# Gate and up matmuls of 11 of 16 blocks as seven block products instead of eight

### What does this kernel compute?

```python
x = x + attention(layernorm(x))      # 1024 wide, the top 32 scores of each query kept
z = layernorm(x)

def _weight_quant(w):                # every weight becomes -1, 0 or 1 times one number
    scale = 1.0 / jnp.clip(jnp.mean(jnp.abs(w)), 1e-05)
    return jnp.clip(jnp.round(w * scale), -1.0, 1.0) / scale
def _act_quant(x):                   # every token: integers -128..127 times its own number
    scale = 127.0 / jnp.clip(jnp.max(jnp.abs(x), axis=-1, keepdims=True), 1e-05)
    return jnp.clip(jnp.round(x * scale), -128.0, 127.0) / scale
def _bitlinear(x, w):
    return jnp.einsum('bsi,oi->bso', _act_quant(x), _weight_quant(w))

gate = silu(_bitlinear(z, w_gate))   # 1024 -> 4096
up = _bitlinear(z, w_up)             # 1024 -> 4096
y = x + _bitlinear(gate * up, w_down)  # 4096 -> 1024
```

### Which lines change?

Group 0 and the first quarter of group 1 (two `oc` steps) stay as they were. The other 11 blocks (4 token tiles by 1024 outputs, "units") compute gate and up each in a "round" by Strassen's scheme: the 512 tokens, the 1024 inputs and the 1024 outputs are halved, and seven products of sums of blocks, of two tiles (`p`) each, take the place of eight. The four quarters of the result for both `p` fill all of PSUM.

- GpSimd forms five sums of weight blocks for each of eight matrix quarters, four bytes at a time as 32-bit integers, through scratch memory. So that no byte goes negative, an offset of 2 or 4 is added to gate and up weights; `ncon` and `nbg` take it back per token, from row sums that VectorE now takes beside the rounding (two halves of 512 in place of one instruction of 1024).
- VectorE forms five sums of activation blocks for each group and `p`.
- In a round, products 2, 5 and 1 start on empty banks. ScalarE copies the first two, negated, to SBUF; their sum is formed by VectorE in group 1 and by GpSimd in groups 2 and 3. VectorE adds sums to what PSUM holds and writes the "seeds" back into PSUM, where products 7 and 6 accumulate on them.
- Weights come by 154 loads of 256 KB into a ring of eight, issued by SyncE, in place of 512 KB loads.

```diff
+UNITS = [(1, q) for q in range(1, 4)] + [(g, q) for g in (2, 3) for q in range(4)]
+GRP_UNITS = {g: [u for u, (gg, q) in enumerate(UNITS) if gg == g] for g in (1, 2, 3)}
...
+PRODUCTS = (2, 5, 1, 4, 3, 7, 6)
+QUAD_PRODUCT = {"21": 4, "12": 3, "11": 7, "22": 6}
+QUADS = [(qd, p) for qd in ("21", "12", "11", "22") for p in range(2)]
...
+R_POOL = 2 * GRP_UNITS[2][0]
+def round_order(r):
+    u = r // 2
+    if r % 2 == 0 and UNITS[u][0] >= 2 and UNITS[u][1] == 0:
+        return [(m, p) for p in range(2) for m in PRODUCTS[:3]] + [(m, p) for m in PRODUCTS[3:] for p in range(2)]
+    return [(m, p) for m in PRODUCTS for p in range(2)]
...
+    def quad(qd, p):
+        return psD[quad_tile(qd, p)][:, 512 * (int(qd[1]) - 1):512 * int(qd[1])]
+    def s_sum(g, p, k):
+        m = 3 * p + k
+        return qx[:, 4 * (g - 1) + m // 2, 4 * (m % 2):4 * (m % 2) + 4, :]
+    def act_block(g, qd, p):
+        hk = int(qd[1]) - 1
+        return qx[:, 4 * g + quad_tile(qd, p), 4 * hk:4 * hk + 4, :]
+    def stationary(g, m, p):
+        return {1: lambda: s_sum(g, p, 2), 2: lambda: s_sum(g, p, 0), 3: lambda: act_block(g, "11", p),
+                4: lambda: act_block(g, "22", p), 5: lambda: s_sum(g, p, 1),
+                6: lambda: act_block(g, "21", p), 7: lambda: act_block(g, "12", p)}[m]()
...
+            def quads_load(s):
+                w, q = s % 2, (1, 2, 3, 0)[s // 2]
+                if s:
+                    e.wait_ge(d_cs[0], 16 * s)
+                else:
+                    e.wait_ge(p_t, PST["p", 15, 1] + 1)
+                    for j in range(4):
+                        e.wait_ge(d_f8[j], 16 * 8)
+                e.dma_start(out=cq[:, 0:4, :], in_=scr_t[w][4 * q:4 * q + 4].rearrange("a p x -> p a x")
+                            ).then_inc(d_ql, 16)
+            def quads_combine(s):
+                w, q = s % 2, (1, 2, 3, 0)[s // 2]
+                b11, b21, b12, b22, c3, c4 = (cq[:, i, :].bitcast(I32) for i in range(6))
+                e.wait_ge(d_ql, 16 * (s + 1))
+                if s:
+                    e.wait_ge(d_cs[1], 16 * s)
+                e.tensor_tensor(out=c3, in0=b12, in1=b22, op=ALU.subtract).then_inc(g_cb, 1)
+                e.tensor_tensor(out=c4, in0=b21, in1=b11, op=ALU.subtract).then_inc(g_cb, 1)
+                e.wait_ge(g_cb, 5 * s + 2)
+                e.dma_start(out=scr_c[w][q, 3:5].rearrange("a p x -> p a x"), in_=cq[:, 4:6, :]
+                            ).then_inc(d_cs[1], 16)
+                e.tensor_tensor(out=b21, in0=b21, in1=b22, op=ALU.add).then_inc(g_cb, 1)
+                e.tensor_tensor(out=b12, in0=b12, in1=b11, op=ALU.add).then_inc(g_cb, 1)
+                e.tensor_tensor(out=b11, in0=b11, in1=b22, op=ALU.add).then_inc(g_cb, 1)
+                e.wait_ge(g_cb, 5 * s + 5)
+                e.dma_start(out=scr_c[w][q, 0:3].rearrange("a p x -> p a x"), in_=cq[:, 0:3, :]
+                            ).then_inc(d_cs[0], 16)
...
+            def n_sum(r):
+                for p in range(2):
+                    e.wait_ge(a_n2, 2 * (r - R_POOL) + p + 1)
+                    e.wait_ge(a_n5, 2 * r + p + 1)
+                    e.tensor_tensor(out=n5b[p][:], in0=n5b[p][:], in1=sg[p][:], op=ALU.add
+                                    ).then_inc(g_n, 1)
...
+            def ring_load(n):
+                r, k = divmod(n, 7)
+                g, q = UNITS[r // 2]
+                if n < N_RING:
+                    e.wait_ge(p_u, 36 if n < 4 else 40)
+                else:
+                    r1, k1 = divmod(n - N_RING, 7)
+                    e.wait_ge(p_s, product_no(r1, PRODUCTS[k1], 1))
+                if n == 0:
+                    for j in range(2):
+                        e.wait_ge(d_cs[j], 16 * 6)
+                elif n == 14 * GRP_UNITS[2][0]:
+                    for j in range(2):
+                        e.wait_ge(d_cs[j], 16 * 8)
+                w = r % 2
+                m = PRODUCTS[k]
+                if m == 2:
+                    src = scr_t[w][4 * q]
+                elif m == 5:
+                    src = scr_t[w][4 * q + 3]
+                else:
+                    src = scr_c[w][q, {1: 0, 7: 1, 6: 2, 3: 3, 4: 4}[m]]
+                e.dma_start(out=ring[n % N_RING], in_=src).then_inc(d_rg[n % N_RING], 16)
...
+                    if g <= 2:
+                        e.wait_ge(v_g, 8 * GRP_UNITS[g + 1][-1] + (5, 7, 6, 8)[cc])
...
+            def products(r):
+                u, w = divmod(r, 2)
+                g, q = UNITS[u]
+                head = w == 0 and u == GRP_UNITS[g][0]
+                if r == 0:
+                    e.wait_ge(a_t, len(PST))
+                    e.wait_ge(d_rg[0], 16)
+                    e.matmul(quad("22", 0), qx[:, 4, 0, :], ring[0][:, 0:512], start=True, stop=True,
+                             skip_group_check=True)
+                for m, p in round_order(r):
+                    n = 7 * r + PRODUCTS.index(m)
+                    if p == 0:
+                        e.wait_ge(d_rg[n % N_RING], 16 * (n // N_RING + 1))
+                    if head and m not in (3, 4):
+                        e.wait_ge(v_ss, 10 * (g - 1) + 2 * (2, 5, 1, 7, 6).index(m) + p + 1)
+                    if m in (2, 5, 1):
+                        qd = {2: "21", 5: "12", 1: "11"}[m]
+                        i = QUADS.index((qd, p))
+                        if r == 0:
+                            if p == 0:
+                                e.wait_ge(v_x2, NT)
+                            elif m == 5:
+                                e.wait_ge(v_h, 39)
+                            else:
+                                e.wait_ge(a_sg, 40)
+                        elif head:
+                            e.wait_ge(v_y, 4 * (g - 2) + quad_tile(qd, p) + 1)
+                        elif w == 1:
+                            e.wait_ge(a_si, 8 * u + i + 1)
+                        else:
+                            e.wait_ge(v_g, 8 * (u - 1) + i + 1)
+                    elif m == 4:
+                        if r < R_POOL:
+                            e.wait_ge(v_n, 2 * r + p + 1)
+                        else:
+                            e.wait_ge(a_n2, 2 * (r - R_POOL) + p + 1)
+                    elif m == 3:
+                        e.wait_ge(a_n5, 2 * r + p + 1)
+                    elif m == 7:
+                        e.wait_ge(v_sd11, 2 * r + p + 1)
+                    else:
+                        e.wait_ge(v_sd22, 2 * r + p + 1)
+                    at = stationary(g, m, p)
+                    qd = {2: "21", 5: "12", 1: "11", 4: "21", 3: "12", 7: "11", 6: "22"}[m]
+                    for ic in range(4):
+                        mm = e.matmul(quad(qd, p), at[:, ic, :], ring[n % N_RING][:, ic * 512:(ic + 1) * 512],
+                                      start=(ic == 0 and m in (2, 5, 1)), stop=(ic == 3),
+                                      skip_group_check=True)
+                    mm.then_inc(p_s, 1)
...
-            for g in range(2, N_GRP):
-                down(g - 2)
-                for m in range(32):
-                    gateup(g, m // 4, m % 4)
+            for r in range(6):
+                products(r)
+            down(0)
+            for r in range(6, 14):
+                products(r)
+            down(1)
+            for r in range(14, 22):
+                products(r)
...
+                off = 0.0 if i >= 32 else (2.0 if chunk_of("B", i)[1] % 4 in (0, 3) else 4.0) * TSC
+                e.activation(out=f8o[i % 4][:], in_=stg[n % 3][:], func=AF.Copy, bias=off,
...
+            def neg_copy2(r, p):
+                e.wait_ge(p_s, product_no(r, 2, p))
+                e.activation(out=sg[p][:], in_=quad("21", p), func=AF.Copy, bias=0.0, scale=-1.0
+                             ).then_inc(a_n2, 1)
+            def neg_copy5(r, p):
+                e.wait_ge(p_s, product_no(r, 5, p))
+                if r == R_POOL and p == 0:
+                    for j in range(4):
+                        e.wait_ge(d_fd[j], 16 * 4)
+                e.activation(out=(n5a if r < R_POOL else n5b)[p][:], in_=quad("12", p), func=AF.Copy,
+                             bias=0.0, scale=-1.0).then_inc(a_n5, 1)
+            def silu_quad(u, i):
+                g, q = UNITS[u]
+                r = 2 * u
+                qd, p = QUADS[i]
+                cc = quad_tile(qd, p)
+                oh = int(qd[1]) - 1
+                c = 4 * g + cc
+                e.wait_ge(p_s, product_no(r, QUAD_PRODUCT[qd], p))
+                if qd == "21":
+                    e.wait_ge(v_sd11, 2 * r + p + 1)
+                elif qd == "12":
+                    e.wait_ge(v_sd22, 2 * r + p + 1)
+                if u == GRP_UNITS[g][0]:
+                    if i == 0:
+                        e.wait_ge(v_scl, 8 * (g + 1))
+                    e.wait_ge(v_kq, 8 * (g - 1) + 2 * cc + 2)
+                e.activation(out=h[cc][:, 1024 * q + 512 * oh:1024 * q + 512 * oh + 512], in_=quad(qd, p),
```

(201 more changed lines are left out.)

116 lines of the change are left out of this document (67 added, 49 removed).

### What does the profiler show before the change?

The page is one execution under the profiler, slowest core; times in us unless marked ns, Lnnn a source line. Parts: engine busy times, 40 slices in busy tenths (PEclk is TensorE's granted clock), DMA queues, the critical chain, the costliest instruction groups (busy, mean ns, idle before and its releaser), DMA issues.

```text
span 1187.8 us, 16799 instructions; the slowest of 8 cores (1183.5 to 1187.8 us)
## 1 busy us (share of the span) xinstructions
PE 1130.8 (95%) x5832; PEld 525.1 (44%) x5832; DVE 622.3 (52%) x906; ACT 571.3 (48%) x561; POOL 252.9 (21%) x326
## 2 busy tenths in 40 slices
PE   6799999999998996899999899999999999999998
PEld 2454444335443443444445344444444444444443
DVE  3818949821599998647884324323335223443211
ACT  1358888634676785747899443502124211215000
POOL 0441011220554565212231543000000000000000
PEclk9899999999998998899999989999999999999999
DMA  9999659533998998999854986575221672213641
GB/s 289 310 199 286 210 191 284 202 107 109 293 279 266 279 268 270 297 292 301 278 179 135 312 265 196 152 155 152 80 71 36 143 177 87 91 37 71 142 107 71
DMA packets 104195, 227.63 MB, mean 192 GB/s; under 512 B 55856, under 2 KB 55856, under 8 KB 91824
## 3 DMA queue, kind: packets, MB, share of 16 engines
q0 software_dynamic: 24976, 137.94, 38.3%
q1 hardware_dynamic: 70976, 72.89, 22.0%
q10 hardware_dynamic: 8160, 15.73, 4.2%
HBM read 188.83 MB, written 29.36 MB: 184 GB/s over the span
## 4 chain that ended last, share of the span: by engine, by line
PE 76%; DVE 8%; issue 7%; DMA 4%; ACT 2%; SPq 1%; POOL 1%; DVEq 0%; ACTq 0%; POOLq 0%
PE psA L944 16%; PE psA L956 16%; PE psA L985 9%; PE psC L985 9%; PE psA L849 5%; PE psC L922 5%; PE psA L886 5%; PE psA L822 4%; DMA xs<-x 3%; PE psA L860 2%; DMA ut<-scr_tu 2%; DVE fh L1781 1%; DVE t L1775 1%; PE psA L889 1%; DVE qinvx L1832 1%
## 5 line engine op out<-in xcount | busy, mean ns | idle before, releaser
L944 PE MATMUL psA<-gt,qx 128*128 128x512 fp8e4 x1024 | 243.6, 381 | 4.9 <-DMA ut<-scr_tu 4.9
L956 PE MATMUL psA<-ut,qx 128*128 128x512 fp8e4 x1024 | 242.5, 380 | 0.5 <-DVE h L1898 0.5
L1350 ACT ACTIVATE sg<-psA,sclg 128x512 f32<-128x512 f32 x128 | 87.5, 685 | 307.1 <-PE psA L944 305.6
L1898 DVE SCALAR_TENSOR_TENSOR h<-psA,sclu,sg 128x512 f32<-128x512 f32 x128 | 95.9, 750 | 227.8 <-PE psA L956 197.3
L944 PEld LDWEIGHTS psA<-gt,qx 128*128 128x128 bf16 x1024 | 99.9, 98 | 124.1 <-issue 7.0
L956 PEld LDWEIGHTS psA<-ut,qx 128*128 128x128 bf16 x1024 | 100.0, 98 | 121.0 <-issue 2.1
L849 PE MATMUL psA<-xn_fm,qx 128*128 128x512 bf16 x512 | 113.1, 379 | 3.0 <-ACT S_sb L1257 2.2
L351 POOL TENSOR_SCALAR stg<-stg,wm,wnm 128x2048 f32<-128x2048 f32 x48 | 104.7, 2181 | 43.6 <-DMA stg<-wd_r 17.2
L985 PE MATMUL psA<-dt,k_fm 128*128 128x512 fp8e4 x512 | 111.2, 379 | 0.0
L985 PE MATMUL psC<-dt,k_fm 128*128 128x512 fp8e4 x512 | 111.2, 379 | 0.0
L1264 ACT ACTIVATE stg<-stg 128x2048 f32<-128x2048 f32 x48 | 91.4, 1904 | 2.2 <-DMA stg<-wg_r 1.5
(11 more groups left out here) (153 smaller groups left out, 1247.1 us busy)
## 6 DMA issues: line engine op xcount, KB each, us to landing
stg<-wg_r POOLq DMA_DIRECT2D x32, 1024.0 KB, 8.1
stg<-wu_r POOLq DMA_DIRECT2D x32, 1024.0 KB, 7.0
stg<-wd_r POOLq DMA_DIRECT2D x32, 1024.0 KB, 9.1
gt<-scr_tg SPq DMA_DIRECT2D x17, 512.0 KB, 6.3
ut<-scr_tu SPq DMA_DIRECT2D x17, 512.0 KB, 8.5
xs<-x SPq DMA_DIRECT2D x16, 512.0 KB, 15.7
x2r<-x SPq DMA_DIRECT2D x16, 512.0 KB, 7.7
scr_x<-x2r SPq DMA_DIRECT2D x16, 512.0 KB, 5.9
```

Of the source, the lines that this page charges most:

```text
L944: mm = e.matmul(psA[cc % 2][:, 0:512], qx[:, c, ic, :], gt[i][:, ic * 512:(ic + 1) * 512], start=(ic == 0), stop=(ic == NE - 1))
L956: mm = e.matmul(psA[cc % 2][:, 512:1024], qx[:, c, ic, :], ut[i][:, ic * 512:(ic + 1) * 512], start=(ic == 0), stop=(ic == NE - 1))
L1350: e.activation(out=sg[cc % 2][:], in_=psA[cc % 2][:, 0:512], func=AF.Silu, bias=0.0, scale=sclg[:, c:c + 1]).then_inc(a_sg, 1)
L1898: e.scalar_tensor_tensor(out=h[cc][:, oc * 512:(oc + 1) * 512], in0=psA[cc % 2][:, 512:1024], scalar=sclu[:, c:c + 1], in1=sg[cc % 2][:], ...
```

### What were the times without the change?

| | before |
|---|---|
| time, median of three runs | 1188.79 us |
| the profiled execution, its span | 1187.8 us (cores 1183.5 to 1187.8) |
| busy TensorE, VectorE | 1130.8 us (95%), 622.3 us (52%) |
| busy ScalarE, GpSimd | 571.3 us (48%), 252.9 us (21%) |
| gate matmuls L944, up matmuls L956 | 1024 each, 243.6 and 242.5 us |
| down matmuls L985 | 1024, 222.4 us |
| DMA | 227.63 MB, mean 192 GB/s |

### What happened to the run time?

The edit cost 4.9% of the run time.

The changed kernel took 1248.72 us against 1189.19 us measured beside it: ratio 1.049, 95% interval 1.0469 to 1.0512. It is slower, by about 58 us. The profiled execution has a span of 1243.8 us, against 1187.8.

What follows compares the result with a forecast made beforehand. TensorE was taken to bound the kernel from the second half on. Matmuls -38, handoffs +7, group ends +6 and first group +10 gave -15 us, about 1173, set to 1170 us as waits may overlap; range 1153 to 1185.

Steps and rivals of the forecast that it cites:

- the price of the weight sums: Ahead of the first group: some 18 MB of loads and stores, down weights queued behind; only the first group's 10 us allowed.
- its 18 MB: Ahead of the first group: the loads and stores that the weight sums need, some 18 MB.
- The removed matmuls, -38 us: In the 22 rounds: each falls from 64 to 56 matmuls of 0.216 us, which takes 38.0 us off the end.
- Handoffs in the rounds, +7 us: In the rounds: TensorE waits for seeds written only about a product earlier, 0.3 us a round, 7 us in all.
- group ends, +6 us: At three group ends: the down projection waits for four VectorE up products, about 2 us each, 6 us.
- The strongest way to slower: Every round: in-order handoffs between VectorE, GpSimd and ScalarE cost 2 us, 44 against 38 saved, about 1195 us; slower overall 0.08.
- The first group loses its own gain of 10 us: First group: busy DMA engines, larger weight bytes and down weights queued behind the sums cost its 10 us gain, nothing more.

### Why was the prediction wrong?

The prediction was 1170 us, 1153 to 1185, with 0.88 for faster; the kernel took 1248.72 us. The failed step is the price of the weight sums. It was put at nothing beyond the 10 us that the first group gains: "I expect the first group to lose its own gain of 10 us, nothing more". What comes before that group had no term in the sum at all.

**The main cause.** The weight sums delay everything ahead of the first Strassen product, which came 79.1 us later than the same place of the kernel before (731.4 against 652.3 us). With the sums left out, and every round of seven products kept, the kernel took 1186.97 us and its first product came at 664.6 us. So the sums cost about 60 us (ratio to the kernel before 1.049 with them, 0.9986 without). With their loads and stores alone it took 1226.14 us, and 1223.62 us with GpSimd's waits for them loosened; with the additions alone 1199.19 us, with both 1248.72 us. The transfers are the largest part (ratio 1.0284 with loosened waits, 35 us), the additions on GpSimd about 9 us, and the rest, some 15 us, appears only when both are there.

**Why the transfers cost so much.** Eight sets move 2.25 MB each (1 MB loaded, 1.25 MB stored), 18.9 million bytes, from 510 to about 730 us. In the changed kernel they run one behind the other in GpSimd's queue, 26.6 us for the set looked at, and GpSimd stood 50.2 us for their landings. With the additions left out it stood 84.8 us, and 46.5 us with the waits loosened, for about the same time of the kernel; in this last form the DMA engines were full. Without sums they were 0.96, 0.85 and 0.49 busy in the three stretches of 50 us from 500 us on, and moved 35.2 MB; with the transfers alone and loosened waits they were 0.98 to 0.99 busy and moved 46.4 MB, 309 GB/s. An estimate from these numbers: 35.2 and 18.9 MB together at 309 GB/s are 175 us, 25 us more than the 150. A 1 MB weight load landed in 22.9 us (median) in that run and in 11.3 us in the changed kernel, where the engines were 0.81 to 0.90 busy; without sums it was 8.1 us. The prediction named the DMA share only at 660 to 700 us, with 0.98 and 0.87 there; it did not ask how full the stretch was into which its 18 MB had to go. In the kernel before that was already nearly full:

```profile
500.00:550.00 50.00, 50.00 (x251) 23.45 (x250) 23.81 (x35) 28.89 (x35) 6.48 (x14) 1.00 0.95 305
550.00:600.00 50.00, 48.08 (x261) 22.95 (x260) 42.28 (x74) 43.55 (x49) 12.94 (x28) 1.00 0.88 274
```

Loads of SyncE slowed down as well as GpSimd's: without sums the 512 KB gate and up loads took 6.1 and 8.8 us, in the changed kernel 10.8 and 15.0, with the transfers alone and loosened waits 14.2 and 19.6. The Trainium skill, page "DMA: Bandwidth & Descriptors", section "Issuing engines are not separate DMA queues", says that transfers of all issuing engines run on the same 16 engines and interleave; the trace agrees with these numbers, and issuing the sums' transfers from another engine would by that not have made room.

**How it reached TensorE.** The layer norm's last small step stands in GpSimd's queue between the sets. ScalarE, which centers the tokens with its result, waited 64.8 us for it, 10.4 before, and TensorE waited 41.9 us for the rounded activations, 2.5 before. With the transfers alone and loosened waits it was 17.1 us, and 11.9 us for gate and up weights on top. Gaps cost twice: from 550 to 600 us TensorE was busy for 22.6 us, its granted clock was 0.73, and eight matmuls after a gap took 3.41 us in place of 1.73, the lower of its two levels. Moving the layer norm's three small steps from GpSimd to VectorE left 28.0 of the 41.9 us and took 1239.87 us, with an interval wide enough to hold no gain; ScalarE then stood 33.9 us for down-weight loads that GpSimd issues between the sets, so those steps alone were not the key.

**The removed matmuls, -38 us: right where nothing was in the way.** Groups 2 and 3 took 97.3 and 97.7 us instead of 110.5 each, 26.0 us less; 8 of 64 matmuls in each of 16 rounds are 27.6 us. From the start of group 2 to the end the kernel saves 25.6 us.

**Handoffs in the rounds, +7 us, and group ends, +6 us: too high.** The prediction allowed for waits on the sums that VectorE writes back into PSUM, and for a wait at each group end. The sixteen rounds of groups 2 and 3 took 195.0 us, and their 896 matmuls at 0.2159 us are 193.4. The 1.6 us between them are the waits at their two group ends; inside these rounds the profile shows no wait of TensorE. A sum written by VectorE took 0.69 us and was ready in time. In the six rounds of the first group TensorE waited 3.4 us for sums of copies. The three group ends cost 2.1 us together. The strongest way to slower that the prediction gave, handoffs of 2 us in every round, was thus the wrong one, though the side was right.

**The first group loses its own gain of 10 us: near in size, in part for another reason.** From first product to group 2 it took 148.0 us, before 145.5, so it lost its 10 us and 2.5 more. The prediction blamed the weights' larger bytes and the sums, behind which the down weights queue. The down weights were indeed the largest wait, 9.2 us; for the weights of the rounds it was 0.6 us. But without sums TensorE still waited 10.9 us for the down weights. With the first group's weight loads cut to 64 of 2048 columns as well it was 11.0 us, and the kernel took 1187.44 us, as without that cut. So neither made the down weights late. The chain shows them waiting for their rounding passes, which ScalarE and GpSimd make in turn; why these come late is not shown.

**What stays open.** Without sums the kernel still only matched the one before, as its profile splits it: first product 12.3 us later, 7.4 us more from there to group 2 (152.9 against 145.5, with the 10.9 us for the down weights), 23.9 us less from there on, 4.1 us less in all. Of the 12.3 us the cause is open; 5.6 us of that were there at the first gate matmul (495.7 against 490.1 us). The row sums beside the rounding and the altered order on VectorE are candidates; no run separated them. How the 35 us of the transfers divide into full engines and waits in GpSimd's queue is not settled either: with loosened waits GpSimd was still held for 46.5 us, on landings that had become slow, and no run had the transfers without such waits.

### What carries over to other kernels?

A cheaper formula for the matmuls pays only from the moment its inputs are there: price the preparation by the stretch into which it falls, and there by the DMA share and GB/s, not by the stretch in which the saving is made. Bytes through scratch memory in a stretch that was already 0.85 to 0.96 busy delayed the loads of GpSimd and of SyncE alike here. And a link of the chain is not yet a wait of TensorE: with the small weight loads the chain went for 16 us through ScalarE and GpSimd between two rounds, while TensorE waited 2.2 us of these.

### What was not expected of the hardware?

- Writing to PSUM from VectorE and letting matmuls accumulate on it cost TensorE nothing that shows: a 128x512 sum took VectorE 0.69 us, and inside the sixteen rounds of groups 2 and 3 TensorE waited for none.
- GpSimd's addition of two 128x512 operands took 1.27 us for 32-bit integers and 1.27 us for f32, nearly twice VectorE's 0.69 us. The Trainium skill, page "GPSIMD Engine Reference", section "Elementwise — side-by-side cycle accounting", has about 2.6 cycles per element for two inputs; an estimate from that at 1.2 GHz is 1.11 us without the start, and the trace agrees with that order.
